# A fused graph-attention layer: third raw buffer, shared coefficient steps, ring filled between the last stores

## The diff under test

The early tiles of adj rotate through three buffers (the third lies in srep, not yet used then), each loaded as two halves with a semaphore each, and VectorE turns each half to bytes on its own. The column-norm steps move into the projection, ScalarE loads its Exp table by a dummy activation, the sign and bias steps go before the exponentials, ScalarE makes copies that VectorE made, the reciprocal of powers of two becomes an xor on the exponent, and the first chunk is scaled before the rest of the coefficients are done. The pack buffers change their order, and ring slots are loaded between the last stores. The fill with ones by TensorE is gone: GpSimd sets accs to ones, and the first sums are not copied out.

```diff
-            bytes_.rearrange("p (k b) -> p k b", k=2) for bytes_ in (
-                rawb[:, IT * PAIR * 4:IT * PAIR * 4 + 2 * PKB],
-                minus[:, :, :].rearrange("p a b -> p (a b)")[:, 912 * 4:912 * 4 + 2 * PKB])]
+
+        early = [raw[:, 0, :, :], raw[:, 1, :, :], srep[:, :, :].rearrange("p a f -> p (a f)").bitcast(i32)
+                 .rearrange("p (i j) -> p i j", j=PAIR)]
+        packs = [wslot[:, 0:2, :],
+                 minus[:, :, :].rearrange("p a b -> p (a b)")[:, 912 * 4:912 * 4 + 2 * PKB]
+                 .rearrange("p (k b) -> p k b", k=2),
+                 wslot[:, 2:4, :],
+                 rawb[:, IT * PAIR * 4:IT * PAIR * 4 + 2 * PKB].rearrange("p (k b) -> p k b", k=2)]
...
-            with sp.Fori(0, EARLY // 2) as m2:
-                for s in range(2):
-                    sp.wait_ge(nat_rdy, m2 * 2 + (s + 1))
-                    load_raw(m2, s)
+
+            for j in range(EARLY):
+                for b in range(2):
+                    if j >= 3:
+                        sp.wait_ge((half_rdy, nat_rdy)[b], j - 2 + 2 * b)
+                    sp.dma_start(early[j % 3].rearrange("p (t b) j -> p t b j", b=2)[:, :, b, :],
+                                 adj_t[:, 0:IT // 2, b, j * PAIR:(j + 1) * PAIR]).then_inc(a_ld[j % 3][b], 16)
...
+            def store_pack(c4, s):
+                hold(sp, hi_rdy, c4 * (2 * NPB) + (2 * s + 10))
+                hold(sp, lo_rdy, c4 * NPB + (s + 5))
+                hold(sp, lom_rdy, c4 * NPB + (s + 3))
+                hold(sp, meta_cp, c4 * (3 * NPB) + (3 * s + 3))
+                h, first_slot = chunk(c4, s)
+                sp.dma_start(pack[h, bass.ds(first_slot, 2), :, :].rearrange("k p b -> p k b"),
+                             packs[s]).then_inc(pk_st[s], 16)
+
+            with sp.Fori(0, H * NCH // NPB - 1) as c4:
                 for s in range(NPB):
-                    hold(sp, hi_rdy, c4 * (2 * NPB) + (2 * s + 10))
-                    hold(sp, lo_rdy, c4 * NPB + (s + 5))
-                    hold(sp, lom_rdy, c4 * NPB + (s + 3))
-                    hold(sp, meta_cp, c4 * (3 * NPB) + (3 * s + 3))
-                    h, first_slot = chunk(c4, s)
-                    sp.dma_start(pack[h, bass.ds(first_slot, 2), :, :].rearrange("k p b -> p k b"),
-                                 packs[s]).then_inc(pk_st[s], 16)
-
-            for s in range(2):
-                sp.wait_ge(pk_st[s], 16 * (H * NCH // NPB + 1))
-            for s in range(NS):
-                sp.dma_start(wslot[:, s, :], pack[0, s, :, :]).then_inc(w_slot[s], 16)
-            sp.wait_ge(pk_st[2], 16 * (H * NCH // NPB + 1))
+                    store_pack(c4, s)
+
+            for s in range(NPB):
+                store_pack(H * NCH // NPB - 1, s)
+                if s % 2 == 1:
+                    sp.wait_ge(pk_st[s - 1], 16 * (H * NCH // NPB + 1))
+                    if s == 3:
+                        sp.wait_ge(pk_st[1], 16 * (H * NCH // NPB + 1))
+                    for k in range(s - 1, s + 1):
+                        sp.dma_start(wslot[:, k, :], pack[0, k, :, :]).then_inc(w_slot[k], 16)
+            sp.wait_ge(pk_st[3], 16 * (H * NCH // NPB + 1))
             load_tile(EARLY + 1, 1)
...
-            pool.wait_ge(bias_rdy, 1)
-            for buf in range(2):
-                pool.tensor_copy(hbias[:, buf, :], bias[:, buf, :]).then_inc(hb_rdy[buf], 1)
+            cf = coef[:, 1:, :, 0]
+            pool.wait_ge(coef_rdy, 1)
+            pool.tensor_scalar(cf, cf, 2.0 ** -12, None, ALU.mult).then_inc(coef_rdy, 1)
             pool.wait_ge(g_rdy, 1)
+            pool.wait_ge(meta_rdy, 2)
...
+            pool.wait_ge(x32_rdy, H * NCH)
+            pool.memset(accs[:, :, :], 1.0).then_inc(out_rdy, 6)
+            pool.wait_ge(bias_rdy, 1)
...
+                if t == QR // 2 - 2:
+                    act.wait_ge(nmax_rdy, 1)
+                    act.activation(wnorm, wn2, ACT.Sqrt, scale=float(C)).then_inc(nsq_rdy, 1)
...
+            act.activation(warm, rstd[:, 0:1], ACT.Exp, scale=0.0)
...
+            act.wait_ge(mag_rdy, 1)
+            hs = meta.rearrange("p h s w -> p (h s) w")
+            act.activation(hs[:, :, 0:2 * SLOTT], dsep.rearrange("p (s w) -> p s w", w=2 * SLOTT), ACT.Copy,
+                           scale=-1.0).then_inc(meta_rdy, 1)
+            for buf in range(2):
+                act.activation(hbias[:, buf, :], dsep[:, buf * NR:(buf + 1) * NR], ACT.Copy,
+                               scale=HUGE).then_inc(hb_rdy[buf], 1)
+            act.activation(bias[:, :, :].rearrange("p h r -> p (h r)"), dsep, ACT.Copy,
+                           scale=HUGE).then_inc(bias_rdy, 1)
+            act.wait_ge(gg_rdy, 1)
+            act.activation(den[0].rearrange("p m h r -> p (m h r)"), gg.rearrange("p m h r -> p (m h r)"),
+                           ACT.Copy).then_inc(den_rdy, 1)
             with act.Fori(0, H * NCH // NPB) as c4:
...
-            act.wait_ge(zero_done, 1)
 
             act.wait_ge(lo_rdy, H * NCH + NPB)
-            act.wait_ge(meta_cp, 3 * H * NCH)
-            with act.Fori(0, NI) as ib:
-                body(ib)
+            at_head(0, 0)
+            at_body(0, 0, 0)
+            with act.Fori(0, NI * H // 2 - 1) as gp:
+                for odd in range(2):
+                    to_next(gp * 2 + odd, odd)
+            to_next(NI * H - 2, 0)
+            for tb in range(1, NB):
+                at_body(1, NI * H - 1, tb)
             sums_out(NI * H)
...
+            def convert(j, half):
+
+                dve.wait_ge(a_ld[j % 3][half], (j // 3 + 1) * 16)
                 if half == 0:
-                    dve.wait_ge(raw_ld[s], (j // 2 + 1) * 32)
                     dve.wait_ge(tp_rdy, j + 1)
-                rows = slice(half * IT // 2, (half + 1) * IT // 2)
-                ins = dve.tensor_scalar(nat[:, s, rows, :], raw[:, s, rows, :], 0.0, float(0xF8), ALU.is_gt, ALU.mult)
-                if half == 1:
-                    ins.then_inc(nat_rdy, 1)
+                dve.tensor_scalar(nat[:, j % 2, half::2, :], early[j % 3][:, half::2, :], 0.0, float(0xF8), ALU.is_gt,
+                                  ALU.mult).then_inc((half_rdy, nat_rdy)[half], 1)
...
+                if t == QR // 2:
+                    dve.wait_ge(nsq_rdy, 1)
+                    link(dve.tensor_scalar(cg, wnorm, 1.0, None, ALU.max))
+                    link(dve.reciprocal(cg, cg))
...
+            dd = sd[:, H:2 * H, :].rearrange("p h r -> p (h r)")
+            dve.tensor_scalar(sgns.bitcast(u32), dd.bitcast(u32), 31, 31, ALU.logical_shift_right,
+                              ALU.logical_shift_left)
+            link(dve.tensor_scalar(dsep.bitcast(u32), dd.bitcast(u32), 0x7FFFFFFF, None, ALU.bitwise_and))
+            link(dve.tensor_scalar(dsep, dsep, LEAST, None, ALU.max))
+            dve.scalar_tensor_tensor(out=dsep.bitcast(u32), in0=dsep.bitcast(u32), scalar=1, in1=sgns.bitcast(u32),
+                                     op0=ALU.bitwise_or, op1=ALU.bitwise_or).then_inc(mag_rdy, 1)
+            for h in range(H):
+                dve.wait_ge(v_rdy, 2 * h + 2)
+                dve.tensor_scalar(gg[:, 0, h, :], vv[:, 0, h, :], cg[:, h:h + 1], 2.0 ** 27, ALU.mult, ALU.mult)
+                dve.tensor_scalar(gg[:, 1, h, :], vv[:, 1, h, :], cg[:, h:h + 1], 2.0 ** 15, ALU.mult, ALU.mult)
+            v0 = vv[:, 0, :, :].rearrange("p h r -> p (h r)")
+            link(dve.tensor_scalar(pat_b, v0, 2.0 ** -28, 2.0 ** 15, ALU.max, ALU.mult, saturate=False))
+            link(dve.tensor_scalar(pat.bitcast(u32), pat.bitcast(u32), BITS, None, ALU.bitwise_and))
+            link(dve.tensor_copy(pw, pat_b))
+
+            link(dve.tensor_scalar(pw.bitcast(u32), pw.bitcast(u32), 0x7F800000, None, ALU.bitwise_xor))
+            g0 = gg[:, 0, :, :].rearrange("p h r -> p (h r)")
+            dve.tensor_tensor(g0, g0, pw, ALU.mult).then_inc(gg_rdy, 1)
+            dve.wait_ge(gg_rdy, 1)
+
+            dve.wait_ge(h_rdy, NR + 4)
+            dve.wait_ge(const_rdy, 7)
+
+            dve.wait_ge(sT_st, 16)
+            scaled_rows(0, 0)
+            link(dve.tensor_scalar(pat.bitcast(u32), pat.bitcast(u32), SIGNS, None, ALU.bitwise_or))
+            hs = meta.rearrange("p h s w -> p (h s) w")
+            dve.tensor_copy(hs[:, :, 2 * SLOTT:METAW].bitcast(u16).rearrange("p s (k c) -> p s k c", c=2),
+                            pat.bitcast(u16).rearrange("p (s k) -> p s k", k=SLOTT).unsqueeze(3)
+                            .broadcast_to([P, H * NS * NB, SLOTT, 2])).then_inc(meta_rdy, 1)
+            scaled_rows(0, 1)
+            gg1, *den1 = (t.rearrange("p m h r -> p (m h r)") for t in (gg, *den))
+            dve.wait_ge(den_rdy, 1)
+            dve.tensor_tensor(den1[1], gg1, den1[0], ALU.subtract).then_inc(g_rdy, 1)
+
+            dve.wait_ge(bias_rdy, 1)
+            w4 = 2 * SLOTT
...
             dve.wait_ge(adjT_rdy, EARLY + 2)
-
-            dve.wait_ge(pk_st[3], 16 * (H * NCH // NPB + 1))
+            dve.wait_ge(coef_rdy, 2)
+
```

(110 more changed lines are left out.)

27 lines of the change are left out of this document (removed).

## The computation

```python
# x [8192, 256] f32, adj [8192, 8192] int32, W [256, 4*64], att [4, 128]
h = relu(layernorm(x))
hw = (h @ W).reshape(n, 4, 64)
e_src = einsum('nhd,hd->nh', hw, att[:, :64])
e_dst = einsum('nhd,hd->nh', hw, att[:, 64:])
scores = leaky_relu(e_src[:, None, :] + e_dst[None, :, :], 0.2)   # a column of adj is i, a row is j
scores = where((adj > 0)[:, :, None], scores, -inf)
alpha = softmax(scores, axis=1)
out = x + einsum('ijh,jhd->ihd', alpha, hw).reshape(n, 256)
```

## Baseline

| what | us |
|---|---|
| median of three runs | 2097.47 |
| profiled execution, its own time | 2096.3 |
| its span | 2094.7 |
| projection: first rows 32, last raw tile landed | 130.2 |
| ScalarE's load of the table for Exp begins | 134.84 |
| VectorE's first step on the exponentials (L658) | 138.18 |
| first scaling of a chunk (L709) begins | 146.64 |
| last low part of a chunk (L480 on ScalarE) ends | 210.0 |
| first matmul of the ring | 222.0 |
| raw loads: DMA share and rate from 40 to 120 us | 0.82, 264 GB/s |
| TensorE busy in 300 to 1000 us | 699.74 of 700 |
| VectorE idle before the plus masks (L763), of it behind ring loads | 85.5, 53.1 |

### One profiled run, no edit

One profiled execution on the slowest core, in us unless ns is written; L12 is line 12 of the kernel. 1 busy time (PEld: TensorE's weight loads), 2 busy tenths in 40 slices (PEclk: granted clock), 3 DMA queues, 4 the chain that ended last, 5 costly groups with the idle time before them and its releaser, 6 DMA issues.

```text
span 2094.7 us, 91843 instructions
## 1 busy us (share of the span) xinstructions
PE 2006.2 (96%) x33576; PEld 1960.8 (94%) x33576; DVE 1865.7 (89%) x3196; ACT 1944.6 (93%) x2160; POOL 215.1 (10%) x272
## 2 busy tenths in 40 slices
PE   5866799999999999999999999999999999999997
PEld 4644799999999999999999999999999999999997
DVE  6768799999999999999999999999999999998775
ACT  4768999999999999999999999999999999999996
POOL 0019001000110100000000100000001100000000
PEclk9989999999999999999999999999999999999999
DMA  8757999999999999999999999999999999993332
GB/s 305 259 189 285 272 276 276 271 272 273 280 277 277 283 273 277 272 276 271 274 279 276 277 282 272 278 276 271 267 279 277 279 278 281 276 276 105 97 93 73
DMA packets 612000, 535.66 MB, mean 256 GB/s; under 512 B 262528, under 2 KB 525184, under 8 KB 611968
## 3 DMA queue, kind: packets, MB, share of 16 engines
q1 hardware_dynamic: 605824, 518.50, 86.3%
q0 software_dynamic: 6144, 16.79, 2.6%
HBM read 448.34 MB, written 26.54 MB: 227 GB/s over the span
## 4 chain that ended last, share of the span: by engine, by line
PE 89%; DMA 3%; DVE 2%; issue 2%; ACT 1%; SPq 1%; POOL 1%; POOLq 0%; ACTq 0%; DVEq 0%
PE acc L952 88%; DMA raw<-in_adj_dram 2%; PE acc L890 1%; SPq L245 1%; ACT adjT L442 1%; DMA pack<-wslot 0%; SPq L251 0%; DVE nat L600 0%; POOL wslot L369 0%; DMA wslot<-pack 0%; DVE plus L615 0%; PE acc L877 0%; DVE minus L558 0%; POOL wslot L366 0%; ACT plus L431 0%
## 5 line engine op out<-in xcount | busy, mean ns | idle before, releaser
L497 ACT ACTIVATE plus<-srep,hbias 128x1024 int8<-128x1024 f32 x1664 | 1738.2, 1156 | 6.3 <-PE acc L926 2.0
L952 PE MATMUL acc<-wslot,plus 128*128 128x130 f16 x16384 | 1096.4, 220 | 11.0 <-ACT accs L521 10.9
L952 PE MATMUL acc<-wslot,minus 128*128 128x130 f16 x16384 | 1096.1, 220 | 0.3 <-DVE minus L771 0.3
L952 PEld LDWEIGHTS acc<-wslot,plus 128*128 128x128 fp8e5 x16384 | 970.4, 98 | 14.0 <-issue 11.3
L952 PEld LDWEIGHTS acc<-wslot,minus 128*128 128x128 fp8e5 x16384 | 971.0, 98 | 0.5 <-issue 0.4
L763 DVE SCALAR_TENSOR_TENSOR plus<-plus,wslot,adjT 128x512 uint32<-128x512 uint32 x1024 | 723.2, 744 | 85.5 <-DMA wslot<-pack 53.1
L771 DVE TENSOR_SCALAR minus<-plus 128x512 uint32<-128x512 uint32 x1024 | 397.5, 424 | 36.1 <-PE acc L952 35.7
L748 DVE TENSOR_SCALAR plus<-srep,wslot 128x1024 uint8<-128x1024 f32 x384 | 292.7, 762 | 41.7 <-DMA wslot<-pack 41.0
L608 DVE TENSOR_SCALAR nat<-raw 128x2048 uint8<-128x2048 int32 x230 | 281.6, 1224 | 0.0
L391 POOL COPY hbias<-bias 128x64 f32 x30 | 12.7, 424 | 1476.9 <-DVE osb L832 1476.9
L521 ACT ACTIVATE accs<-acc 128x390 f32<-128x390 f32 (+1 forms) x198 | 73.2, 475 | 62.7 <-PE acc L952 62.7
(11 more groups left out here) (108 smaller groups left out, 468.8 us busy)
## 6 DMA issues: line engine op xcount, KB each, us to landing
raw<-in_adj_dram SPq DMA_DIRECT2D x512, 512.0 KB, 4.7
wslot<-pack SPq DMA_DIRECT2D x516, 275.0 KB, 4.4
srep<-srow SPq DMA_DIRECT2D x33, 512.0 KB, 4.8
pack<-wslot SPq DMA_DIRECT2D x16, 550.0 KB, 3.1
adjT<-in_x_dram SPq DMA_DIRECT2D x4, 2048.0 KB, 17.7
osb<-in_x_dram POOLq DMA_DIRECT2D x64, 128.0 KB, 5.3
out_dram<-osb POOLq DMA_DIRECT2D x64, 128.0 KB, 4.1
pack<-raw SPq DMA_DIRECT2D x8, 550.0 KB, 3.3
```

The lines of the kernel that those rows point to most:

```text
L497: ins = act.activation(cm[:, :, b].bitcast(mybir.dt.int8), srep[:, odd, :], ACT.Identity, bias=hbias[:, odd, r + b:r + b + 1], scale=HUGE)
L952: ins = pe.matmul(group(m, i), rows, wts[:, 2 * k + b, m, 0:GW], start=first and tt == 0 and b == 0 and i == rows_in(bank)[0], stop=False, ...
```

## On the chip

Change in run time: -0.66%.

The kernel after takes 2084.81 us, median of four runs (2083.89 to 2085.51), against 2097.59 (2097.35 to 2098.27) for the kernel before beside it: a ratio of 0.9934, with a 95% interval of 0.9922 to 0.9947, that is 12.8 us less. The profiled execution took 2085.22 us, its span is 2083.3.

A forecast was written before the change was run, and what follows sets the result against it. It took TensorE's ring, busy 699.74 of 700 us, as the bound, so time saved ahead of it comes off the end. Gains of 5, 6.5 and 7 sum to 18.5 us: 2079 us, range 2070 to 2087.

The forecast's parts named there:

- the projection: Matmuls on adj tiles, before the coefficients: a third raw buffer removes VectorE's 18.7 us of load waits, gaining only 5 us.
- the coefficients: From VectorE's first step on the exponentials through the scaled chunks: shorter steps and a hidden table load, minus 6.5 us.
- the start of the ring: After the last low part: early slot loads and no sums' copy bring the first matmul near 213.5, net minus 7 us.
- a price of 1.5: At the ring's first steps: ScalarE's two comparisons of 1.05 us each against TensorE's 1.83 a step give back about 1.5.
- The ring's first matmul sets the end, us for us: Whole ring: TensorE is busy 699.74 of 700 us, so whatever brings its first matmul forward comes off the end.
- Two terms: Before and between first chunks: about 2 of 8.5 us remain to the first scaling; steps put between chunks cost some 1.2.
- The third term: Before the exponentials: ScalarE's table load of 1.3 us is hidden, as part of the minus 6.5 us.
- The way to slower: Ring without mask stock: half of VectorE's 53.1 us load waits reaching TensorE costs 26 us, 2105 us; slower given 0.03.

## Looking back

### Why the prediction was right in its direction, and 6 us too low

The forecast was 2079 us, in a range of 2070 to 2087; measured were 2084.81, a ratio to before of 0.9934. Three parts ahead of the ring were to bring 18.5 us: the projection 5, the coefficients 6.5, the start of the ring 8.5 less a price of 1.5. In the two traces they brought 8.4, 4.2 and 6.7, the ring's first block cost 4.1, and its later blocks lost 3.8, for which the forecast had no term: 11.4 us at the end of the span, 12.8 in the medians. Errors of both signs partly cancelled, so that the time fell inside the range is in part luck.

**The ring's first matmul sets the end, us for us.** This was the premise, and the step that failed. The first matmul came 19.3 us earlier, at 202.67 in place of 222.00; the end came 11.4 earlier in the profiles. The ring itself became 8.0 us longer, where 1.5 had been allowed for its start. I had read TensorE's 699.74 us of 700 as a rate that can't change. It did change: 12299 matmuls in that stretch in place of 12327.

**What lengthened the ring: about half is the place of its loop in TensorE's instructions, half the first block.** Without the fill of the banks TensorE's queue is 37 instructions shorter ahead of the ring. Behind the first head (four blocks), 40 of 124 blocks then pause at their third matmul, 4.3 us in all. With 37 idle instructions put there the pauses are gone and the kernel takes 2079.30 us, 5.5 less than a kernel with the loop in the new place beside it (2084.81). That this is also the time that had been forecast is chance, as the parts above show. All of the kernels tried fall in two classes by that place alone: no pauses with the loop in the old place (four kernels, the kernel before among them), 40 to 43 in the new (four). What holds the third matmul back stays open. That it is the supply of instructions I infer and have not shown: the pause always stands at the same instruction of the inner loop's body, shortly after its start, and no semaphore is there. In the four kernels with the loop in the new place 163 of 328 blocks of that loop pause before 1866 us, and 1 of 32 behind, where the DMA engines' share falls from 0.98 to 0.36; so the pauses also go with the load on them. The Trainium skill (Runtime: NRT & Kernel Launch, section "Instruction fetch mechanics") says that instructions stream in blocks of 256 and that crossing a block's edge is mostly hidden, but that a taken branch to a target outside the two blocks at hand has to wait for a fetch. By the second a loop's place can matter, as it did here. But the trace shows no such fetch at each pass: the queues that the profile names instruction moved 33 packets, 0.39 MB, in the whole run, 32 and 0.38 before. Which edge or which branch it is, no run here shows.

**The projection: 5 us forecast, 8.4 in the trace, and by a reason that was half right.** VectorE's waits for raw tiles did vanish. But the credit went to the third buffer, and two buffers whose tiles are loaded as two halves end the projection at 123.1 us, three with whole tiles at 124.5, three with halves at 124.0; two with whole tiles at 133.8. Either halves or a third buffer frees the loads, worth 9.2 us (2094.21 with two buffers and whole tiles against 2085.02 with three, side by side), the largest part of the gain. The size was too small in part because a tile's own chain without a load in it takes 3.28 us and not 3.4; over 26 tiles that would be 3.1 us, an estimate. What else made it too small is not shown.

**The coefficients: 6.5 forecast, 4.2 in the traces.** Two terms were mis-sized. From VectorE's first step on the exponentials to the first scaled chunk about 2 us were to remain of 8.5, and 3.19 did. From the first scaling to the last low part (the last of the weights' steps ahead of the ring) the chunks take 65.6 us in place of 63.4, where 1.2 had been allowed for the steps put between them. The third term came out nearly as forecast: ScalarE's load of its table for Exp, 1.28 us, was to be hidden, and from its start to VectorE's first step on the exponentials it is 2.25 us in place of 3.34, because VectorE fills that time with other steps. No run undid this part alone, so its size rests on the two traces; nor did one undo the slots' loads between the last stores.

**The start of the ring: 7 forecast net, about 4 measured.** The first matmul came 5.3 us after the last low part, in place of 12.0; 3.5 had been forecast. With the old start put back (the fill with ones and the copy of the sums), and the loop so in its old place, the kernel took 2083.47 us, 4.2 more than with the new start and the loop in its old place. The price was named as ScalarE's two comparisons a step, 1.5 us; but ScalarE compared without a pause from 197.90 on, and it was VectorE that came late. With no stock of masks, TensorE waited for it 1.76 and 0.46 us in the first block, in which VectorE waits 1.59 and 1.22 us behind loads and has an epilogue to do as well. That block took 4.1 us more than before the change, 2.4 with the idle instructions. The half clock (0.50, 1.2 of 2.4 GHz, until 208.5, against a start at 202.7) looks like a price, and none could be measured: with TensorE kept busy and the clock full from 200.9 on, the kernel took 2081.14 us, not less than 2079.30, and TensorE waited 2.7 us for masks (there the clock was at half again from 217.9 to 221.2).

**The way to slower** that was named, waits behind ring loads that reach TensorE, came only in that first block, where the loads held VectorE up for 2.8 us and TensorE waited 2.2 for masks. VectorE's waits behind ring loads at the plus masks grew from 53.1 to 65.8 us over the span, and TensorE shows no wait for a mask after the first block.

So the main cause of the outcome, 12.8 us faster, is the loads of the projection, which no longer wait for the conversion of a whole tile two tiles earlier (9.2 us). The start of the ring (4.2) and the coefficients with the earlier slots (about 5, by the difference of the others and not by a run) add to it, and the same change lost 5.5 us by moving the ring's loop (4.3 of them seen as pauses in the trace).

### What to carry to other kernels

When instructions are taken away ahead of a long loop of an engine that is busy all the time, compare the loop's rate before and after (instructions in equal windows), and not only its start: a few hundredths of a microsecond a turn can eat the gain, and here 37 idle instructions put ahead of the loop, in a wait, gave it back (other counts were not tried). Where a buffer's refill waits for a whole conversion, loading and converting the tile as two halves with a semaphore each did here what another buffer does, without its memory (projection ended at 123.1 us against 124.5); try one before paying for both. An engine that starts earlier into a pipeline without stock waits in its first block for the next slowest engine, so count that engine's work there, extras included.

### What the runs showed of the hardware that was not expected

The place of a loop on TensorE's queue changed its rate by 0.24% (1802.2 us against 1806.5 from the second head on, the same instructions in the loop), with 105 to 170 ns in place of 57 between the second and the third matmul of a block, in about a third of the blocks. The half clock (0.50, 1.2 of 2.4 GHz) at the ring's start cost nothing that could be measured, as the masks and not TensorE bound the first block. And ScalarE loaded its table, 1.28 us, at the dummy activation that asks for it, behind its last copy; it was nearly free all the same, because VectorE had steps of its own to do until the exponentials came (no wait shown from 126.11 to 128.60).
